# A graph network on one core: PSUM copies as operands of DVE compares, and edge weights applied by ACT

## The edit

Four things change. Round two's one-hots stay unweighted; ACT scales each gathered block by the edge weights in place (`weigh_messages`), and PE waits for that instead of for the landing. PE makes a group's counts ahead of its sums. In the edge round one compare of 128x1024 becomes eight `tensor_scalar` compares of 128x128 with the destination as a per-partition scalar. Three tables (the low numbers for setup's compares, the block numbers and the MLP's last weights) are copied to unused columns of PSUM and read from there.

```diff
+        def last_weights():
+            return ps4[:, 1024:1024 + HID]
+        def block_numbers():
+            return ps4[:, 1024 + HID:1024 + HID + NB]
+        def low_numbers():
+            return psS[0][:, 4 * P - HB:4 * P]
...
+            def weigh_messages(body, n):
+                act.wait_ge(r_land[n % NS], landed(R1, body, n))
+                for j in range(TPG):
+                    row = slots[n % NS][:, j * D:(j + 1) * D]
+                    m = act.activation(row, row, ACT.Copy, scale=wedge[:, bass.ds(body * (BODY * TPG) + n * TPG + j, 1)])
+                m.then_inc(r_rows, 1)
...
                 for g in range(NG):
+                    weigh_messages(0, g)
                     block_stage(g % 2, g // 2 + R2N)
                     early_n2(g)
...
+            act.copy(last_weights(), w2r[:, :]).then_inc(k_ready, 1)
+            act.copy(block_numbers(), iota[:, 0:NB]).then_inc(k_ready, 1)
...
                 for g in range(NG):
                     b, it = g % 2, g // 2
-                    pe.wait_ge(r_land[g % NS], landed(R1, 0, g))
+                    block_counts4(b, it + R2N)
+                    pe.wait_ge(r_rows, g + 1)
                     window_sums(both(slots[g % NS]), b, it + R1.g0)
-                    block_counts4(b, it + R2N)
                     early_n2(g)
...
+            link(dve.tensor_copy(low_numbers(), iota[:, 0:HB]))
...
-                    link(dve.tensor_tensor(one, iota[:, 0:HB].unsqueeze(1).broadcast_to(spanof),
+                    link(dve.tensor_tensor(one, low_numbers().unsqueeze(1).broadcast_to(spanof),
...
-            def make_onehots(b, base, w, it, raw_count, weights):
-                if weights is None:
-                    compare(b, base, w, it).then_inc(r_oh[b], 1)
-                else:
-                    compare(b, base, w, it).then_inc(r_ohraw[b], 1)
-                    dve.wait_ge(r_ohraw[b], raw_count + 1)
-                    dve.tensor_tensor(tiles(onehot[:, b, :]), tiles(onehot[:, b, :]), columns(weights, it, b),
-                                      ALU.mult).then_inc(r_oh[b], 1)
+            def make_onehots(b, base, w, it):
+                compare(b, base, w, it).then_inc(r_oh[b], 1)
...
-                                  iota[:, 0:NB].unsqueeze(1).broadcast_to([P, TPG, NB]),
+                                  block_numbers().unsqueeze(1).broadcast_to([P, TPG, NB]),
...
             def compare16(b, base, w, it):
-                dve.tensor_tensor(tiles(ohN[:, b, :]), iota[:, window(base, w)].unsqueeze(1).broadcast_to([P, TPG, P]),
-                                  columns(dstf, it, b), ALU.is_equal).then_inc(m_oh[b], 1)
+                for j in range(TPG):
+                    m = dve.tensor_scalar(ohN[:, b, j * P:(j + 1) * P], iota[:, window(base, w)], column(dstf, it, b, j),
+                                          None, ALU.is_equal)
+                m.then_inc(m_oh[b], 1)
...
-                dve.tensor_tensor(e3, e3, w2r[:, :].unsqueeze(1).broadcast_to([P, TPG, HID]), ALU.mult).then_inc(m_dot[b], 1)
+                dve.tensor_tensor(e3, e3, last_weights().unsqueeze(1).broadcast_to([P, TPG, HID]), ALU.mult).then_inc(m_dot[b], 1)
```

More of the change, by code:

```diff
@@ L265, in gnn_program @@
         s_gate = sem("s_gate")
-        r_ohraw = sem2("r_ohraw")
+        r_rows = sem("r_rows")
+        k_ready = sem("k_ready")
         r_oh = sem2("r_oh")
@@ L274, in gnn_program, with __init__ @@
         class Round:
-            def __init__(self, number, weighted, gathered, first):
+            def __init__(self, number, gathered, first):
                 self.g0 = number * NIT
-                self.w0 = weighted * NIT
                 self.gathered = gathered
@@ L284, in gnn_program @@
         r_land = [sem(f"r_land{k}") for k in range(NS)]
-        R0, R1, R2b, R3 = Round(0, 0, None, 0), Round(1, 0, None, 1), Round(2, 0, None, 0), Round(3, 0, m_gath, 0)
+        R0, R1, R2b, R3 = Round(0, None, 0), Round(1, None, 1), Round(2, None, 0), Round(3, m_gath, 0)
         USES = NG // NS
@@ L1005, in whole_n2 @@
                 store_products(c)
+            def weigh_messages(body, n):
[4 more added lines that the diff above has]
+                m.then_inc(r_rows, 1)
             with act.If(more > 0):
-                with act.Fori(0, NIT) as it:
-                    for b in range(2):
-                        block_stage(b, it + R2N)
+                with act.Fori(0, NBODY) as body:
+                    for n in range(BODY):
+                        weigh_messages(body, n)
+                        block_stage(n % 2, body * HALFB + n // 2 + R2N)
                 summed(R1)
@@ L1447, in _ @@
                         b, it = n % 2, body * HALFB + n // 2
-                        pe.wait_ge(r_land[n % NS], landed(R1, body, n))
+                        block_counts4(b, it + R2N)
+                        pe.wait_ge(r_rows, body * BODY + n + 1)
                         segment_sums(both(slots[n % NS]), b, (it + R1.g0) * nwin)
-                        block_counts4(b, it + R2N)
                 with pe.Fori(0, NCH) as c:
@@ L1810, in columns, with column @@
                 return table[:, bass.ds(it * (2 * TPG) + b * TPG, TPG)].unsqueeze(2).broadcast_to([P, TPG, P])
+            def column(table, it, b, j):
+                return table[:, bass.ds(it * (2 * TPG) + b * TPG + j, 1)]
             def compare(b, base, w, it):
@@ L1860, in add_group, with ring_round @@
                 return base, q
-            def ring_round(R, weights, n0, messages):
+            def ring_round(R, n0, messages):
                 with dve.Fori(0, NBODY) as it:
@@ L1870, in finish @@
                             with dve.Fori(1, more + 1) as w:
-                                make_onehots(b, base, w, pair, pair * nwin + w, weights)
+                                make_onehots(b, base, w, pair)
                                 add_sums(b, base, w, q + w, q)
@@ L1875, in ring_round @@
                         pair = it * HALFB + n // 2
-                        make_onehots(b, load_base(pair, b), 0, pair, pair * nwin, weights)
+                        make_onehots(b, load_base(pair, b), 0, pair)
                         if n0 is not None:
@@ L1885, in ring_round, with plain_groups @@
                     finish(BODY - 1)
-            def plain_groups(R, weights, n0, messages, then):
+            def plain_groups(R, n0, messages, then):
                 def finish(g):
@@ L1898, in plain_groups @@
                     bases[g] = load_base(it, b)
-                    make_onehots(b, bases[g], 0, it, it + R.w0, weights)
+                    make_onehots(b, bases[g], 0, it)
                     if n0 is not None:
@@ L1909, in plain_groups, with round_ @@
                 finish(NG - 1)
-            def round_(R, weights, l=0, n0=None):
+            def round_(R, l=0, n0=None):
                 with dve.Fori(0, NIT) as it:
@@ L1914, in round_ @@
                     q = (l * NIT + it + R.g0) * nwin
-                    qw = (it + R.w0) * nwin
                     for b in range(2):
@@ L1919, in round_ @@
                         bases.append(load_base(it, b))
-                        make_onehots(b, bases[b], 0, it, qw, weights)
+                        make_onehots(b, bases[b], 0, it)
                     for b in range(2):
@@ L1924, in round_ @@
                             with dve.Fori(1, more + 1) as w:
-                                make_onehots(b, bases[b], w, it, qw + w, weights)
+                                make_onehots(b, bases[b], w, it)
                                 add_sums(b, bases[b], w, q + w, q)
@@ L2000, in _ @@
             with dve.If(more > 0):
-                ring_round(R0, None, R1N, True)
+                ring_round(R0, R1N, True)
                 with dve.Fori(0, NCH) as c:
@@ L2004, in _ @@
             with dve.If(more < 1):
-                plain_groups(R0, None, R1N, True, early_n1)
+                plain_groups(R0, R1N, True, early_n1)
                 whole_n1(NCH - 1)
@@ L2052, in _ @@
             with dve.If(more > 0):
-                ring_round(R1, wedge, R2N, False)
+                ring_round(R1, R2N, False)
                 with dve.Fori(0, NCH) as c:
@@ L2056, in _ @@
             with dve.If(more < 1):
-                plain_groups(R1, wedge, R2N, False, early_n2)
+                plain_groups(R1, R2N, False, early_n2)
                 whole_n2(NCH - 1)
@@ L2072, in source_marks @@
                 dve.tensor_tensor(draft[b][:, GE:].rearrange("p (j s) -> p j s", s=NB),
-                                  iota[:, 0:NB].unsqueeze(1).broadcast_to([P, TPG, NB]),
+                                  block_numbers().unsqueeze(1).broadcast_to([P, TPG, NB]),
                                   srchi[:, bass.ds(pair * (2 * TPG) + b * TPG, TPG)].unsqueeze(2).broadcast_to([P, TPG, NB]),
                                   ALU.is_equal).then_inc(e_ohT[b], 1)
+            dve.wait_ge(k_ready, 2)
             def compare16(b, base, w, it):
```

(8 more changed lines are left out.)

## The program it belongs to

```python
# layer 0
msg = (x @ W)[src] * (edge_attr @ edge_w);      out = segment_sum(msg, dst) + b
# layer 1
ht = einsum('ni,rio->nro', h, weight)           # 8 relations
msg = ht[src, edge_types] * edge_norm[:, None]; out = relu(segment_sum(msg, dst) + bias)
# layer 2
h = gelu(concat([x[row], x[col]]) @ mlp_w1 + mlp_b1)
edge_weight = sigmoid(h @ mlp_w2 + mlp_b2)      # then degrees and a normalised weighted sum
# layer 3, four times
agg = segment_sum(x[src], dst); x = relu((x + agg) @ W1[l] + b1[l]) @ W2[l] + b2[l]
```

## Where the time went without the edit

| what | value |
|---|---|
| time, median of 3 runs | 4971.17 us (4966.95 to 4977.39) |
| the profiled execution | 4970.43 us, span 4968.5 us |
| busy, whole span | PE 3459.5, DVE 2342.3, ACT 1325.7, GpSimd (POOL) 2481.9 us |
| 100 to 1200 us (round one) | PE 886.6, DVE 616.3, ACT 309.6, POOL 804.3 us |
| 1300 to 2300 us (round two) | PE 661.9, DVE 566.7, ACT 240.9, POOL 740.1 us; granted PE clock 0.80 |
| 2450 to 3450 us (edge round) | PE 390.9, DVE 525.3, ACT 429.1, POOL 657.8 us; granted PE clock 0.56 |
| round two, one-hots times weights (L1822) | 98 of 1225 ns |
| edge round, compare (L2078) and product with the last weights (L2097) | 98 of 1225 ns, 98 of 685 ns |

### Profiler output for the unedited kernel

One profiled execution on the slowest core, in us unless ns is written; L12 is line 12 of the kernel. 1 busy time (PEld: TensorE's weight loads), 2 busy tenths in 40 slices (PEclk: granted clock), 3 DMA queues, 4 the chain that ended last, 5 costly groups with the idle time before them and its releaser, 6 DMA issues. The chain is left out here.

```text
span 4968.5 us, 66383 instructions
## 1 busy us (share of the span) xinstructions
PE 3459.5 (70%) x22480; PEld 2273.1 (46%) x22480; DVE 2342.3 (47%) x5012; ACT 1325.7 (27%) x3052; POOL 2481.9 (50%) x2412
## 2 busy tenths in 40 slices
PE   3888888885676767753333333357769999999997
PEld 3555555553454545542222222256664555555554
DVE  6655555554556565644454444457771131310303
ACT  1223223332222222223443443446660010100101
POOL 3777777775777777757777777731100000000001
PEclk7999999997888888875555555569989999999998
DMA  3334444442333333326666666667657767678584
GB/s 95 101 118 124 125 127 130 131 127 85 92 101 101 101 93 101 99 83 176 188 190 185 187 190 191 186 207 249 234 207 296 301 226 299 253 273 314 212 315 143
DMA packets 509158, 863.91 MB, mean 174 GB/s; under 512 B 111675, under 2 KB 284775, under 8 KB 508868
## 3 DMA queue, kind: packets, MB, share of 16 engines
q1 hardware_dynamic: 345136, 545.24, 31.3%
q0 software_dynamic: 90496, 189.62, 15.4%
q10 hardware_dynamic: 73236, 125.49, 7.0%
HBM read 632.93 MB, written 227.18 MB: 173 GB/s over the span
## 5 line engine op out<-in xcount | busy, mean ns | idle before, releaser
L1592 PE MATMUL psS<-big,xsb 128*128 128x448 f16 x2744 | 972.1, 354 | 16.1 <-issue 8.5
L1592 PE MATMUL psA<-big,xsb 128*128 128x448 f16 x2744 | 971.8, 354 | 0.0
L729 POOL DMA_INDIRECT big<-xw_rows,srci x784 | 781.5, 997 | 310.9 <-issue 238.7
L759 POOL DMA_INDIRECT big<-axt_rows,srci x784 | 801.4, 1022 | 264.9 <-issue 230.3
L729 POOL DMA_INDIRECT big<-ht_rows,reli x784 | 788.1, 1005 | 276.7 <-issue 231.0
L1336 PE MATMUL psS<-big 128*128 128x128 f32 x3136 | 516.1, 334 | 310.4 <-DMA big<-ht_rows,reli 309.1
L1336 PEld LDWEIGHTS psS<-big 128*128 128x128 f32 x3136 | 485.7, 244 | 381.4 <-DMA big<-ht_rows,reli 346.1
L1472 PE MATMUL ps<-identh,xsb 128*128 128x128 bf16 x784 | 101.5, 311 | 598.1 <-DVE xsb L2078 598.1
L792 POOL DMA_DIRECT2D x_rows<-y x12 | 11.3, 945 | 960.7 <-DVE y L2335 943.0
L2292 DVE SCALAR_TENSOR_TENSOR acc<-psS,invs,acc 128x448 f32 x56 | 38.3, 684 | 913.0 <-PE psA L1592 913.0
L858 ACT CAST xsb<-ps 128x416 f16<-128x416 f32 x392 | 197.8, 505 | 759.2 <-PE ps L1373 758.9
(11 more groups left out here) (273 smaller groups left out, 4981.9 us busy)
## 6 DMA issues: line engine op xcount, KB each, us to landing
big<-A_rows SPq DMA_DIRECT2D x112, 2744.0 KB, 13.2
A_rows<-xsb ACTq DMA_DIRECT2D x196, 416.0 KB, 2.6
xg_rows<-big SPq DMA_DIRECT2D x98, 512.0 KB, 3.9
big<-xg_rows SPq DMA_DIRECT2D x98, 512.0 KB, 3.8
marks_rows<-big SPq DMA_DIRECT2D x98, 354.0 KB, 5.0
big<-marks_rows SPq DMA_DIRECT2D x98, 354.0 KB, 4.6
big<-srcq_list SPq DMA_DIRECT2D x98, 256.0 KB
ht_rows<-big ACTq DMA_DIRECT2D x28, 512.0 KB
```

Of the source, the lines that this page charges most:

```text
L729: pool.indirect_dma_start(ring[g % len(ring)][:, j * D:(j + 1) * D], None, table[:, :], bass.IndirectOffsetOnAxis(ap=lists[:, g * TPG + j: ...
L759: pool.indirect_dma_start(wide[g % NS][:, j, :], None, axt_rows[:, :], bass.IndirectOffsetOnAxis(ap=srci[:, g * TPG + j:g * TPG + j + 1], ...
L1592: m = pe.matmul(sums, xs[:, t, k, :], Aring[:, r, :, t, :], start=(t == 0), stop=(t == NB - 1))
```

## A guess before measuring

GpSimd's gathers were taken to set each round's length. Setup minus 18, round two minus 25, edge round minus 50 and a last weighting plus 2 sum to minus 91 us, so 4880 us was predicted, range 4848 to 4925.

## Measured

New time over old: 0.9852, so faster.

The changed kernel takes 4896.39 us (4893.95 to 4900.26) against 4970.94 us of the kernel before in the same comparison: ratio 0.9852, 95% interval 0.9841 to 0.9862, or 74.6 us less. 4880 was predicted, range 4848 to 4925.

The account below looks back on a forecast made before the run.

Parts of the forecast that it names:

- What bounds: All three rounds: GpSimd's gathers set each round's length, with PE, DVE and ACT busy for at most 81% of any such stretch.
- Round two: minus 25 us: Round two: one of two SBUF products per group goes, and with it 25 us of the gathers' excess.
- The comparison with round one: Basis for round two's term: round one, setup aside, shows 27 us of excess with one SBUF product, against 51 with two.
- the compare that stays could move the sum by 30 us either way: Round two: the single compare left may fall onto a gather in nearly every group or none, some 30 us either way.
- Edge round: minus 50 us: Edge round: compare and product stop holding gathers, marks and small instructions stay; minus 50 of 64 us of excess.
- Setup: minus 18: Setup: four gathers of 2.23, 6.25, 7.15 and 6.42 us fall to 0.94, minus 18 us.
- The strongest way to slower: Round two: gathers wait 2.2 us in each of 98 groups, time about 5100 us; slower by over 0.2% given 0.04.
- The 2 us for a last weighting: End of round two: ACT's weighting, 2.44 us for eight rows, is paid once; plus 2 us.

## Afterwards

### Why the prediction was right within its range and wrong in one term

Main cause of the measured 74.6 us: GpSimd, whose gathers set the length of three rounds, was held less often by DVE instructions. The edge round became 55.5 us shorter, because its compare of 1.23 us was cut into eight small ones and the product with the MLP's last weights behind it took an operand from PSUM (33.0 and 22.5 us of it, by the profiled execution with the compare alone cut); round one became 14.1 us shorter, because setup's four compares of 6.69 us read a PSUM copy. Round two, where the change does most, gave nothing.

- *What bounds.* The forecast held that GpSimd's gathers set the length of all three rounds. The trace agrees: in round two DVE was relieved of 124 us and ACT given 196 us, and the round moved by 1.6 us; in the edge round the mean gather fell by 71 ns, which times 784 is 56 us, and the round fell by 55.5.
- *Round two: minus 25 us, measured zero.* This is the step that failed. The forecast priced the product that goes at half of the round's excess, as if each SBUF instruction held gathers by its length. With round two's part alone the kernel took 0.9997 (0.9984 to 1.0009) of the time before. The product stood 0.03 us behind a compare of its own length. A held gather ends 0.81 us after the compare, the next starts 0.30 us later and is delayed only by what is still running 0.13 us into it: 1.24 us behind the compare's end, when the product of 1.22 us is in its last hundredths. It held no gather in 84 groups; moved to 2.6 us or more behind the compare it held one in 85 of 85, and the kernel took 36 us more. The comparison with round one (27 us of excess with one such instruction, 51 with two) misled: the compare itself cost 34.7 us of excess in 84 groups of round two, where it held a gather in 73, and 11.7 us in 79 groups of round one, where it held one in 41, since there it mostly began just after a gather's start, in 55 groups 0.1 to 0.3 us into one. The forecast did say that the compare that stays could move the sum by 30 us either way. After the change it held gathers in 65 of 82 groups, so the unfavourable side of this came true, and it was so before the change as well.
- *Edge round: minus 50 us, measured 55.5.* Right in size, by a sum whose parts were off, so in part by luck. The forecast gave the 50 us to the compare and the product and let the marks compare keep its share. In the kernel before the product with the last weights held no gather, so reading its operand from PSUM, alone, moved nothing (ratio 1.0004). The compare and, locked to its phase, a marks compare of 0.48 us did the holding, in 75 of 77 and 78 of 79 groups (34 and 13 of 50 us of excess); after the whole change the marks compare held 4 in 76. With only the compare cut the kernel took 33 us less, for then the product began to hold (51 of 78 groups). With the whole change but that operand back in SBUF it took 4920.2 instead of 4896.4 us. Taking the operand from PSUM pays only once the compare is cut.
- *Setup: minus 18, measured 17 alone* (11 to 23), of which 14.0 us show in round one, as 14.1 in the whole change. The four held gathers lost their 18 us; the gathers behind them, which now fall otherwise beside the compare that stays, took back about 4 us (26.3 us of excess before, 30.3 after).
- *The strongest way to slower*, that weighting and counts ahead of the sums make GpSimd, which may be two groups ahead of the sums, wait 2.2 us in each group, did not come: gathers waited 5.5 us for sums in 1300 to 2200 us, against 6.7 before.
- *The sum.* 18 + 25 + 50 - 2 = 91 was forecast; without the 25 it is 66, with the edge round's 5.5 more 72, with round one's 4 less 68, and the two profiled executions differ by 69.0. The 2 us for a last weighting can't be seen: the stretch behind round two became 2.3 us shorter. The parts run alone give 33 (compare) + 19 (operand, on top of it) + 17 (setup) = 69 us, and 74.6 were measured for the whole. The 5 us between are within what the intervals leave open. The time lies in the range because the range was wide enough for the 25 us that did not come.

Not tried: cutting the compare that stays in rounds one and two, which held gathers for 38.7 us in round two from 1300 us on after the change. Nor was the edge round's compare kept whole with an operand in PSUM, so it isn't shown that cutting it is the better way.

### What to carry to other kernels

Where GpSimd issues indirect gathers back to back, its mean instruction against the undisturbed one is what DVE's instructions beside it cost; look for which DVE instruction is running when a gather starts, and for how long after, instead of adding up DVE's lengths. Of a chain of such instructions that ends within about 1.24 us of the first, only the first costs anything: here removing a later one gave nothing, and removing the first uncovered the next. So test such parts together as well as alone.

### What the hardware showed that was not expected

A gather can be held by a wide compare only at its start. A compare that began 0.05 us before the gather's start or earlier held it, every time; one that began 0 to 0.12 us after it did not in 215 cases, ran its 1.22 to 1.26 us, and the gather took its usual time. A compare that began 0.17 us into a gather took 1.23 us, and the gather 0.94.

The hold works the other way too. The marks compare of 128x1024 bf16, 0.48 us alone, has a mean of 606 ns in the changed kernel: where it starts 0.53, 0.60 or 0.65 us into a gather it takes 0.66, 0.59 or 0.54 us, so that it ends 1.19 us into the gather, as if from such a start it could begin no earlier than 0.71 us into it. Not every earlier start waits: with the compare alone cut, marks compares that began 0.22 us into a gather took 0.48 us and left it at 0.95, and those that began 0.43 to 0.45 us into one took 0.48 us too, beside gathers of 1.03 to 1.05 us. In the kernel before it started 1.06 us after a gather's start, so after its end, took 0.48 us, and held the next gather. The same section of the Trainium skill says that whichever of the two engines starts first has the shared pair and the other waits; the marks compare agrees, in both orders, but for the starts at 0.22 to 0.45 us. The section has the pair held for the whole instruction; here a gather held DVE only until about 0.71 of its 0.94 us, and a compare with two SBUF inputs that began inside a gather not at all.

A released gather fixes the phase of those behind it, so that collisions are not left to chance: a marks compare of 0.48 us met a gather in 78 of 79 groups, and a product of 0.68 us in none of 78, with about 1.25 us from gather to gather.
